# Deformable 3x3 convolution after an attention layer on one core: the middle tap of the sampling matmuls held once instead of twice, one more tile prepared ahead of a branch, and one of the two last stores issued by ScalarE

## The chip, the cores and the metric

One Trainium2 chip, one of its cores. The metric is the device time of one execution in microseconds (us), taken as the median of several runs. The engines named below are TensorE (PE in the profile; its weight loads are PEld), VectorE (DVE), ScalarE (ACT), GpSimd (POOL) and SyncE (SP), which issues most of the transfers.

## The reference

All data is float32. The input is one 64 x 64 image with 64 channels. Two layers are added to it, each behind a group normalisation. The first is an attention along one image axis with eight heads, with a layer norm in front and a sigmoid gate. The second, on which the change bears, is a deformable 3 x 3 convolution: an ordinary convolution yields two offsets and a mask for each of nine taps at each pixel, each tap is read by bilinear interpolation at its shifted place, and the nine samples of 64 channels are multiplied by a 576 x 64 matrix.

```
x = x + attention(gn(x))
y = gn(x)
off = conv3x3(y) + offset_bias              # 27 numbers for each pixel
g    = base + patch + off[:18]              # y and x of each of the 9 taps
mask = sigmoid(off[18:])
bil  = sum over 4 corners (w * y_padded[corner]) * mask     # 9 taps x 64 channels
x = x + bil.reshape(9 * 64) @ kernel.reshape(576, 64) + bias
```

## The kernel before

The 4096 pixels are 32 tiles of 128 pixels (`NT = 32`). Each engine has a program of its own in a fixed order written out by hand, and they meet at semaphores (`S["..."]`); nothing is reordered at run time except that weight loads run ahead of matmuls. Attention runs first, one tile per step. Then the statistics of the second normalisation, the offset convolution (`convolve`, in two halves `s_`, each of nine taps) and its transposes (`offsets`) follow, and then the sampling, which is where most of the change lies.

Sampling of tile j, if no offset is above two pixels, which holds for this input:

- VectorE builds the interpolation weights as dense tables. `weigh_lines` makes hat functions for groups of tiles (`HATS`: tiles 0 and 1, tiles 2 and 3, then groups of four). `windowed(j, b)` multiplies them out into `ws[:, b]`: 9 taps x 128 pixels, over 128 places of a window. `b` is one of two buffers.
- TensorE turns the nine 128 x 128 tables (`tables_T`) into banks 0 to 2 of PSUM, and ScalarE copies them into `wsT` (`tables`), three taps to a bank and a copy.
- TensorE multiplies the window of the image (`win`, loaded by SP into one of four buffers) with the tables: 16 matmuls for each tile (eight sub-windows `s_` and two halves `g`). Half g = 0 takes taps 0 to 4 into PSUM partitions 0 to 63, half g = 1 takes taps 4 to 8 into partitions 64 to 127. So the middle tap is computed for all pixels in both halves, and each matmul has 5 taps x 2 x 8 = 80 columns. ScalarE copies the result into `smp` (two copies of 320 columns).
- TensorE multiplies `smp` with the kernel `kwd` (10 matmuls with 64 columns: five slots `k`, two halves `h` of the pixels). Slot 0 of `kwd` is zero for the second half of the partitions, so that tap 4 counts once.
- VectorE adds the result to `Y` into `SQ` (`finish`), and SP stores `SQ` (`results`).

In TensorE's order a step t is: tables of tile t, sampling of tile t - 1, kernel product of tile t - 2. The tables of tiles 0 to 2 and the sampling of tile 0 are done before a flag (`beyond`) is known. It says whether some offset is too large. VectorE reduces all offsets to one number, TensorE transposes a column for it, VectorE compares, and each engine then loads the flag from memory and branches. Only behind the branch does the loop of steps go on.

Of the kernel before, what the change touches and what calls it, by code (L numbers as in the profile page):

```python
# [12 lines left out]
P = 128  # L13
N = 64
L = 64
C = 64
# [31 lines left out]
def build(nc, x, ln_g, ln_b, Wq, Wk, Wv, Wg, bg, Wo, bo, kern, bias, okern, obias, out):  # L48
    with ExitStack() as ctx:
# [53 lines left out]
        kw = sb("kw", [P, 5, C])  # L103
        kwd = sb("kwd", [P, LO, C])
        wof = sb("wof", [P, KS, 32])
# [38 lines left out]
        wsT = sb("wsT", [P, 2, KS, P])  # L144
        smp = sb("smp", [P, 2, LO, P])

# [62 lines left out]
        def live(t, lag):  # L209

            return not isinstance(t, int) or 0 <= t - lag < NT
# [10 lines left out]

        N_W, N_SMALL, N_PAD = 14, 13, 2 * YB
        PRE, PRE2 = 4, 8
# [9 lines left out]
        HATS = [(0, 2), (2, 4)] + [(j, j + 4) for j in range(4, NT, 4)]  # L234
        HALF = NT // 2

        def image(i):
# [9 lines left out]
        def columns_of(ap, r, s_):  # L247

            return ap[:].rearrange("p (r q s i) f -> p r s i q f", r=2, q=4, s=2)[:, r, s_]

        def slot(j):
# [17 lines left out]
        def _(sp):  # L269
# [15 lines left out]
            for q in range(4):  # L285
                smalls.append((obT[32 * q:32 * q + NOFF], obias.rearrange("(f o) -> f o", o=1)))
            smalls += [                       (kw[:, 0:4, :], kern.rearrange("a b c f -> (a b c) f")[0:512].rearrange("(q p) f -> p q f", p=P)),
                       (kw[0:C, 4, :], kern.rearrange("a b c f -> (a b c) f")[512:576])]
            for g, first in ((0, 0), (1, LO)):
                smalls.append((kwd[C * g:C * g + C, g:LO, :], kern.rearrange("a b c f -> c (a b) f")[:, first:first + LO - g, :]))  # L290
            assert len(smalls) == N_SMALL
# [42 lines left out]
            def results():  # L334
                for first, last in zip(RESULTS, RESULTS[1:]):
                    sp.wait_ge(S["fin"], last)
                    for h in range(2):
                        sp.dma_start(out_t[h][:, first:last], SQ[h * 64:h * 64 + 64, first:last, :]).then_inc(S["out_done"], 16)
                sp.wait_ge(S["out_done"], 2 * 16 * (len(RESULTS) - 1))
# [34 lines left out]
        def _(pool):  # L374
# [82 lines left out]
            pool.wait_ge(S["ws0_ok"], 1)  # L457
            nc.gpsimd.memset(kwd[C:P, 0, :], 0.0).then_inc(S["ws0_ok"], 1)
            pool.wait_ge(S["ws0_ok"], 2)

# [84 lines left out]
        def _(act):  # L545
# [82 lines left out]
            def tables(j, b):  # L628
                past(act, S["smp_ps"], j - 1)
                for a in range(3):  # L630
                    act.wait_ge(S["wsT_ps"], j * 3 + (a + 1))
                    nc.scalar.activation(wsT[:, b, 3 * a:3 * a + 3].rearrange("s k t -> s (k t)"), bank[a][:, 0:3 * P], ACT.Copy).then_inc(S["wsT_ok"], 1)  # L632

            def body(t, u):
                if live(t, 0) and t > 2:
                    tables(t, u % 2)
                if live(t, 1):
                    j, b = t - 1, (u - 1) % 2
                    act.wait_ge(S["smp_ps"], j + 1)
                    past(act, S["z_ok"], j - 1)  # L640
                    for h in range(2):
                        i = nc.scalar.activation(smp[:, b].rearrange("c k (r n) -> c (k r) n", r=2)[:, :, 32 * h:32 * h + 32],  # L642
                                                 bank[3 + h][:, 0:LO * 64].rearrange("c (m n) -> c m n", n=32), ACT.Copy)
                    i.then_inc(S["smp_ok"], 1)
# [35 lines left out]
            with act.Else():  # L680
                samples_T(0, 0)
                samples_T(1, 1)
                with act.Fori(0, NT // 2 - 1) as r:
                    for b in range(2):
                        samples_T(r * 2 + (2 + b), b)

        @block.vector
        def _(dve):
# [222 lines left out]
            def body(t, u):  # L911
                if live(t, 0):
                    if t > 2:
                        windowed(t, u % 2)
                    if t + 2 in [first for first, last in HATS] and t:
                        weigh_lines(HATS.index([g for g in HATS if g[0] == t + 2][0]))
                if live(t, 3):
                    finish(t - 3, 1 + u)
# [23 lines left out]
            weigh_lines(1)  # L942
            windowed(2, 0)
            dve.wait_ge(S["off_ok"], 2)
            nc.vector.tensor_reduce(far8[:, 0:1], off[:, 0:NT // 2, 0:2 * KS], AX.XY, ALU.max, apply_absolute_value=True).then_inc(S["far_ok"], 1)
# [88 lines left out]
        def _(pe):  # L1034
# [213 lines left out]
            def tables_T(j, b):  # L1248
                pe.wait_ge(S["ws_ok"], j + 1)
                past(pe, S["wsT_ok"], j * 3)  # L1250
                for k in range(KS):
                    i = nc.tensor.transpose(bank[k // 3][:, k % 3 * P:k % 3 * P + P], ws[:, b, k], ident[:])  # L1252
                    if k % 3 == 2:
                        i.then_inc(S["wsT_ps"], 1)

            def body(t, u):
                if live(t, 0) and t > 2:
                    tables_T(t, u % 2)
                if live(t, 1):
                    j, b, w = t - 1, (u - 1) % 2, (u - 1) % NW  # L1260
                    pe.wait_ge(S["wsT_ok"], j * 3 + 3)
                    pe.wait_ge(s_win[w], windows_in(t - 1, w))
                    past(pe, S["smp_ok"], j)
                    for s_ in range(SUB):
                        for g, k0 in ((0, 0), (1, KS - LO)):
                            i = nc.tensor.matmul(  # L1266
                                bank[3 + s_ // 4][C * g:C * g + C, 0:LO * 64].rearrange("c (k r n) -> c k r n", k=LO, r=2)[:, :, :, s_ % 4 * SH:s_ % 4 * SH + SH],
                                win[:, w, s_ * C:s_ * C + C],
                                wsT[:, b, k0:k0 + LO].rearrange("s k (r n) -> s k r n", r=2)[:, :, :, s_ * SH:s_ * SH + SH], start=True, stop=True)
                    i.then_inc(S["smp_ps"], 1)  # L1270
                if live(t, 2):
                    j, b = t - 2, (u - 2) % 2
                    pe.wait_ge(S["smp_ok"], j + 1)
                    past(pe, S["fin"], j - 1)
                    for k in range(LO):
                        for h in range(2):
                            i = nc.tensor.matmul(bank[6 + b][64 * h:64 * h + 64, 0:C], smp[:, b, k, 64 * h:64 * h + 64], kwd[:, k], start=(k == 0), stop=(k == LO - 1))  # L1277
                    i.then_inc(S["z_ok"], 1)
# [7 lines left out]
            pe.wait_ge(S["grow_ok"], 1)  # L1286
            convolve(1, (4, 0, 1, 2, 3))
            offsets(0)
            convolve(1, (5, 6, 7, 8)).then_inc(S["off_ps"], 1)
            tables_T(0, 0)  # L1290
# [3 lines left out]
            pe.wait_ge(S["off_ok"], 2)  # L1294
            body(1, 1)
            tables_T(2, 0)
            pe.wait_ge(S["far_ok"], 3)
            nc.tensor.transpose(bank[7][0:1, 256:256 + P], far[:], ident[:]).then_inc(S["farT_ok"], 1)

            def turn(j, b):  # L1300
# [52 lines left out]
```

## Time and profile before

| | us |
|---|---|
| median of 3 runs | 264.52 |
| lowest and highest run | 263.84 to 266.64 |
| the profiled execution, its own time | 264.27 |
| its span in the trace | 262.5 |
| busy in the span: TensorE, VectorE, ScalarE, GpSimd | 239.9 (91%), 180.6 (69%), 172.1 (66%), 68.5 (26%) |

The profiled execution is 0.25 us below the median, and 1.77 us of its time lie outside the span of the trace. Times in the rows below are us from the start of the span. A row of the timeline gives the start, how long the merged run of instructions took from its first start to its last end, engine, line, operation, tiles, shapes and count; in brackets stands the idle time before it and what ended it. float32 matmuls show as two records each, so that 16 matmuls are x32; a transpose is one record.

### The profile page before, as it was taken

The page shows a single profiled execution, that of the slowest core. Times are in us where ns is not written, and L with a number is a line of the kernel's source. Part 1 is how long each engine was busy: PE and PEld are TensorE (multiplying, and loading weights), DVE is VectorE, ACT ScalarE, POOL GpSimd, SP SyncE. Part 2 cuts the span into 40 slices and gives each one's busy share as a digit, 9 for nine tenths or more (in the row PEclk, how much of TensorE's full clock was granted, in tenths as well). Part 3 has the DMA queues.
Part 4 walks back from the last instruction along what each step waited for, and adds up shares of the span by engine and source line. Part 5 has one row for each costly group of instructions (what it writes and reads, how often), then busy time and mean ns, then how long its engine had stood idle before and what let it go on. Part 6 is the DMA issues. An engine that isn't in the chain of part 4 may idle for free.

```text
span 262.5 us, 13380 instructions
## 1 busy us (share of the span) xinstructions
PE 239.9 (91%) x5566; PEld 206.6 (79%) x5566; DVE 180.6 (69%) x643; ACT 172.1 (66%) x411; POOL 68.5 (26%) x230
## 2 busy tenths in 40 slices
PE   6798989999999999999989987599999999999993
PEld 6486768877787788888877756599999999999983
DVE  0477988888888887877876368757767575857420
ACT  1546778777877877788766427266677676766761
POOL 2004948600598318942236200000000000000000
PEclk9999999999999999999999999999999999999999
DMA  7730000001000010001000222222232222322352
GB/s 127 105 54 17 4 5 5 2 5 36 10 5 4 10 33 10 4 2 31 19 4 14 43 72 90 88 84 85 86 101 85 87 85 86 105 85 86 103 123 43
DMA packets 23911, 13.42 MB, mean 51 GB/s; under 512 B 19562, under 2 KB 19818, under 8 KB 23850
## 3 DMA queue, kind: packets, MB, share of 16 engines
q1 hardware_dynamic: 20682, 11.89, 17.3%
q10 hardware_dynamic: 3168, 0.66, 1.6%
q8 instruction: 45, 0.74, 1.3%
q14 instruction: 16, 0.13, 0.2%
HBM read 10.19 MB, written 2.34 MB: 48 GB/s over the span
## 4 chain that ended last, share of the span: by engine, by line
PE 74%; DVE 12%; ACT 4%; issue 4%; DMA 3%; DVEq 0%; SPq 0%; ACTq 0%
PE psum L1266 14%; PE psum L1252 13%; PE psum L1159 9%; PE psum L1277 7%; PE psum L1130 6%; PE psum L1086 5%; PE psum L1080 4%; PE psum L1140 4%; PE psum L1070 4%; ACT vv L585 3%; DMA X<-in_x 3%; PE psum L1237 2%; DVE mx L805 2%; PE psum L1038 2%; DVE ws L901 2%
## 5 line engine op out<-in xcount | busy, mean ns | idle before, releaser
L632 ACT ACTIVATE wsT<-psum 128x384 f32<-128x384 f32 x96 | 40.2, 492 | 13.6 <-PE psum L1252 13.6
L1266 PE MATMUL psum<-wsT,win 128*64 128x80 f32 x1024 | 42.5, 236 | 2.1 <-issue 1.8
L1266 PEld LDWEIGHTS psum<-wsT,win 128*64 128x64 f32 x1024 | 37.4, 137 | 7.6 <-ACT wsT L632 4.9
L1252 PE MATMUL psum<-ident,ws 128*128 128x128 f32 x288 | 38.5, 279 | 4.0 <-DVE ws L904 3.6
L642 ACT ACTIVATE smp<-psum 128x320 f32<-128x320 f32 x64 | 24.5, 435 | 22.3 <-PE psum L1266 22.3
L901 DVE TENSOR_TENSOR ws<-tg 128x144 f32<-128x144 f32 (+2 forms) x192 | 37.4, 264 | 0.3 <-PE psum L1252 0.2
L1252 PEld LDWEIGHTS psum<-ident,ws 128*128 128x128 f32 x288 | 30.9, 141 | 6.9 <-DVE ws L904 5.0
L1159 PE MATMUL psum<-xT,wqkg 64*128 64x128 f32 x384 | 30.0, 287 | 3.9 <-ACT vv L585 3.6
L922 DVE TENSOR_TENSOR SQ<-psum,Y 128x64 f32<-128x64 f32 x32 | 7.1, 223 | 34.7 <-PE psum L1277 34.7
L1159 PEld LDWEIGHTS psum<-xT,wqkg 64*128 64x128 f32 x384 | 24.7, 187 | 6.6 <-issue 5.7
L594 ACT ACTIVATE pr<-pr 128x512 f32<-128x512 f32 x32 | 20.2, 630 | 12.6 <-DVE pr L808 12.6
L805 DVE TENSOR_REDUCE mx<-psum 128x8 f32<-128x512 f32 x32 | 22.1, 691 | 6.8 <-PE psum L1130 6.6
L1277 PE MATMUL psum<-kwd,smp 128*64 128x64 f32 x640 | 24.1, 222 | 0.3 <-ACT smp L642 0.3
L808 DVE TENSOR_TENSOR pr<-psum,mx 128x512 f32<-128x512 f32 x32 | 22.1, 691 | 1.1
L585 ACT ACTIVATE vv<-psum 128x256 f32<-128x256 f32 x32 | 12.3, 383 | 15.0 <-PE psum L1140 15.0
L1277 PEld LDWEIGHTS psum<-kwd,smp 128*64 128x64 f32 x640 | 21.7, 138 | 0.4 <-ACT smp L642 0.4
L1094 PE MATMUL psum<-vv,pT 64*64 64x33 f32 x1024 | 20.9, 217 | 0.3 <-issue 0.2
L1094 PEld LDWEIGHTS psum<-vv,pT 64*64 64x64 f32 x1024 | 20.1, 134 | 1.0 <-issue 0.7
L1086 PE MATMUL psum<-ident,pr 128*128 128x128 f32 x128 | 19.3, 273 | 0.8 <-ACT pr L594 0.8
L575 ACT ACTIVATE tg<-psum,bgh 128x128 f32<-128x128 f32 x64 | 19.7, 364 | 0.0
L573 ACT ACTIVATE qk<-psum 128x512 f32<-128x512 f32 x32 | 18.6, 581 | 1.0 <-PE psum L1159 1.0
L1130 PEld LDWEIGHTS psum<-qk 32*64 32x64 f32 x1024 | 12.3, 131 | 8.6 <-issue 8.2
(157 smaller groups left out, 392.6 us busy)
## 6 DMA issues: line engine op xcount, KB each, us to landing
win<-padded SPq DMA_DIRECT2D x32, 128.0 KB
win<-padded SPq DMA_DIRECT2D x32, 124.0 KB
out<-SQ SPq DMA_DIRECT2D x6, 128.0 KB, 4.1
padded<-X SPq DMA_DIRECT2D x42, 16.0 KB
X<-in_x SPq DMA_DIRECT2D x2, 256.0 KB, 5.8
X<-in_x ACTq DMA_DIRECT2D x2, 256.0 KB, 5.9
padded<-X SPq DMA_DIRECT2D x16, 14.0 KB
out<-SQ SPq DMA_DIRECT2D x2, 96.0 KB, 2.3
```

Of the source, the lines that this page charges most:

```text
L632: nc.scalar.activation(wsT[:, b, 3 * a:3 * a + 3].rearrange("s k t -> s (k t)"), bank[a][:, 0:3 * P], ACT.Copy).then_inc(S["wsT_ok"], 1)
L642: i = nc.scalar.activation(smp[:, b].rearrange("c k (r n) -> c (k r) n", r=2)[:, :, 32 * h:32 * h + 32], bank[3 + h][:, 0:LO * 64].rearran ...
L805: nc.vector.tensor_reduce(mx[:, b].rearrange("p (h a) -> p h a", h=4), sc, AX.X, ALU.max).then_inc(S["mx_ok"], 1)
L808: nc.vector.tensor_tensor(pr[:, b].rearrange("p (a h k) -> p h a k", a=2, k=64), sc, mx[:, b].rearrange("p (h a) -> p h a", h=4).unsqueeze ...
L901: i = nc.vector.tensor_tensor(to, across.unsqueeze(3).to_broadcast([P, 3, TX, n]), down[:, :, y0:y0 + n].unsqueeze(2).to_broadcast([P, 3, ...
L1086: i = nc.tensor.transpose(pT_ps[:, hp * P:hp * P + P], pr[:, j % 2, hp * P:hp * P + P], ident[:])
L1094: i = nc.tensor.matmul(o_ps[64 * lh:64 * lh + 64, h2, hp * VW:(hp + 1) * VW], pT[rows_, j % 2, hp * P + lh * 64:hp * P + lh * 64 + 64], vv ...
L1130: i = nc.tensor.matmul(s_ps[toks, h, a * 64:a * 64 + 64], qk[rows_, b, 0, a, toks], qk[rows_, b, 1, a, toks], start=True, stop=True, tile_ ...
L1159: i = nc.tensor.matmul(bank[r][:, a * P:a * P + P], wqkg[rows_, a], xT[rows_, u % 4], start=True, stop=True)
L1252: i = nc.tensor.transpose(bank[k // 3][:, k % 3 * P:k % 3 * P + P], ws[:, b, k], ident[:])
L1266: i = nc.tensor.matmul(bank[3 + s_ // 4][C * g:C * g + C, 0:LO * 64].rearrange("c (k r n) -> c k r n", k=LO, r=2)[:, :, :, s_ % 4 * SH:s_ ...
L1277: i = nc.tensor.matmul(bank[6 + b][64 * h:64 * h + 64, 0:C], smp[:, b, k, 64 * h:64 * h + 64], kwd[:, k], start=(k == 0), stop=(k == LO - 1))
```

## The change

Four edits come together.

1. The tables are laid out in `wsT` as 18 blocks of 64 columns: taps 0 to 3, then tap 4 for the first half of the pixels, then taps 5 to 8, then tap 4 for the second half. Half g = 0 of the sampling takes the first nine blocks and half g = 1 the last nine, so that tap 4 is computed once for each pixel, and a matmul has 9 x 8 = 72 columns. ScalarE's three copies of `wsT` become two of 512 columns and one of 128 (`TURNS`), its copies of `smp` 288 columns. `kwd` has a sixth slot: the kernel product still has ten matmuls with 64 columns, and in its last pair both halves read the same block of `smp`, each against a kernel slot of which one half is zero. One more small load and one more clearing of half a slot go with that.
2. The tables of tile 3 (VectorE's `windowed(3, 1)` and TensorE's `tables_T(3, 1)`) and the sampling of tile 1 are put ahead of the branch.
3. The second half of the offset convolution runs two taps, not five, before the transposes of the first half's result, and seven after them.
4. Of the two stores of the last two tiles, ScalarE issues the second.

```diff
@@ -103,3 +103,3 @@
         kw = sb("kw", [P, 5, C])
-        kwd = sb("kwd", [P, LO, C])
+        kwd = sb("kwd", [P, LO + 1, C])
         wof = sb("wof", [P, KS, 32])
@@ -144,3 +144,3 @@
         wsT = sb("wsT", [P, 2, KS, P])
-        smp = sb("smp", [P, 2, LO, P])
+        smp = sb("smp", [P, 2, KS, 64])
@@ -222,3 +222,3 @@
-        N_W, N_SMALL, N_PAD = 14, 13, 2 * YB
+        N_W, N_SMALL, N_PAD = 14, 14, 2 * YB
         PRE, PRE2 = 4, 8
@@ -236,2 +236,5 @@
+
+        TURNS = (0, 1, 2, 3), (5, 6, 7, 8), (4,)
+
         def image(i):
@@ -250,2 +253,7 @@
+        def turned_at(b, a):
+
+            halves = wsT[:, b].rearrange("s k (r n) -> s (k r) n", r=2)
+            return halves[:, KS - 1::KS] if a == 2 else halves[:, KS * a:KS * a + KS - 1]
+
         def slot(j):
@@ -288,4 +296,5 @@
                        (kw[0:C, 4, :], kern.rearrange("a b c f -> (a b c) f")[512:576])]
-            for g, first in ((0, 0), (1, LO)):
-                smalls.append((kwd[C * g:C * g + C, g:LO, :], kern.rearrange("a b c f -> c (a b) f")[:, first:first + LO - g, :]))
+
+            kern_c = kern.rearrange("a b c f -> c (a b) f")
+            smalls += [(kwd[0:C, 0:LO, :], kern_c[:, 0:LO, :]), (kwd[C:P, 0:LO - 1, :], kern_c[:, LO:KS, :]), (kwd[C:P, LO, :], kern_c[:, LO - 1, :])]
             assert len(smalls) == N_SMALL
@@ -336,3 +345,4 @@
                     sp.wait_ge(S["fin"], last)
-                    for h in range(2):
+
+                    for h in range(2 if last < NT else 1):
                         sp.dma_start(out_t[h][:, first:last], SQ[h * 64:h * 64 + 64, first:last, :]).then_inc(S["out_done"], 16)
@@ -457,4 +467,5 @@
             pool.wait_ge(S["ws0_ok"], 1)
-            nc.gpsimd.memset(kwd[C:P, 0, :], 0.0).then_inc(S["ws0_ok"], 1)
-            pool.wait_ge(S["ws0_ok"], 2)
+            nc.gpsimd.memset(kwd[C:P, LO - 1, :], 0.0).then_inc(S["ws0_ok"], 1)
+            nc.gpsimd.memset(kwd[0:C, LO, :], 0.0).then_inc(S["ws0_ok"], 1)
+            pool.wait_ge(S["ws0_ok"], 3)
@@ -631,3 +642,3 @@
                     act.wait_ge(S["wsT_ps"], j * 3 + (a + 1))
-                    nc.scalar.activation(wsT[:, b, 3 * a:3 * a + 3].rearrange("s k t -> s (k t)"), bank[a][:, 0:3 * P], ACT.Copy).then_inc(S["wsT_ok"], 1)
+                    nc.scalar.activation(turned_at(b, a), bank[a][:, 0:len(TURNS[a]) * P].rearrange("s (m n) -> s m n", n=64), ACT.Copy).then_inc(S["wsT_ok"], 1)
@@ -641,4 +652,3 @@
                     for h in range(2):
-                        i = nc.scalar.activation(smp[:, b].rearrange("c k (r n) -> c (k r) n", r=2)[:, :, 32 * h:32 * h + 32],
-                                                 bank[3 + h][:, 0:LO * 64].rearrange("c (m n) -> c m n", n=32), ACT.Copy)
+                        i = nc.scalar.activation(smp[:, b, :, 32 * h:32 * h + 32], bank[3 + h][:, 0:KS * 32].rearrange("c (m n) -> c m n", n=32), ACT.Copy)
                     i.then_inc(S["smp_ok"], 1)
@@ -685,2 +695,4 @@
                         samples_T(r * 2 + (2 + b), b)
+            act.wait_ge(S["fin"], NT)
+            act.dma_start(out_t[1][:, RESULTS[-2]:NT], SQ[64:P, RESULTS[-2]:NT, :]).then_inc(S["out_done"], 16)
@@ -912,3 +924,3 @@
                 if live(t, 0):
-                    if t > 2:
+                    if t > 3:
                         windowed(t, u % 2)
@@ -943,2 +955,3 @@
             windowed(2, 0)
+            windowed(3, 1)
             dve.wait_ge(S["off_ok"], 2)
@@ -1250,22 +1263,24 @@
                 past(pe, S["wsT_ok"], j * 3)
-                for k in range(KS):
-                    i = nc.tensor.transpose(bank[k // 3][:, k % 3 * P:k % 3 * P + P], ws[:, b, k], ident[:])
-                    if k % 3 == 2:
-                        i.then_inc(S["wsT_ps"], 1)
+                for a, taps_ in enumerate(TURNS):
+                    for n, k in enumerate(taps_):
+                        i = nc.tensor.transpose(bank[a][:, n * P:n * P + P], ws[:, b, k], ident[:])
+                    i.then_inc(S["wsT_ps"], 1)
+
+            def samples(j, b, w):
+                pe.wait_ge(S["wsT_ok"], j * 3 + 3)
+                pe.wait_ge(s_win[w], windows_in(j, w))
+                past(pe, S["smp_ok"], j)
+                for s_ in range(SUB):
+                    for g in range(2):
+                        i = nc.tensor.matmul(
+                            bank[3 + s_ // 4][C * g:C * g + C, 0:KS * 32].rearrange("c (m n) -> c m n", n=32)[:, :, s_ % 4 * SH:s_ % 4 * SH + SH],
+                            win[:, w, s_ * C:s_ * C + C],
+                            wsT[:, b].rearrange("s k (r n) -> s (k r) n", r=2)[:, KS * g:KS * g + KS, s_ * SH:s_ * SH + SH], start=True, stop=True)
+                i.then_inc(S["smp_ps"], 1)
             def body(t, u):
-                if live(t, 0) and t > 2:
+                if live(t, 0) and t > 3:
                     tables_T(t, u % 2)
-                if live(t, 1):
-                    j, b, w = t - 1, (u - 1) % 2, (u - 1) % NW
-                    pe.wait_ge(S["wsT_ok"], j * 3 + 3)
-                    pe.wait_ge(s_win[w], windows_in(t - 1, w))
-                    past(pe, S["smp_ok"], j)
-                    for s_ in range(SUB):
-                        for g, k0 in ((0, 0), (1, KS - LO)):
-                            i = nc.tensor.matmul(
-                                bank[3 + s_ // 4][C * g:C * g + C, 0:LO * 64].rearrange("c (k r n) -> c k r n", k=LO, r=2)[:, :, :, s_ % 4 * SH:s_ % 4 * SH + SH],
-                                win[:, w, s_ * C:s_ * C + C],
-                                wsT[:, b, k0:k0 + LO].rearrange("s k (r n) -> s k r n", r=2)[:, :, :, s_ * SH:s_ * SH + SH], start=True, stop=True)
-                    i.then_inc(S["smp_ps"], 1)
+                if live(t, 1) and t > 2:
+                    samples(t - 1, (u - 1) % 2, (u - 1) % NW)
                 if live(t, 2):
@@ -1274,5 +1289,6 @@
                     past(pe, S["fin"], j - 1)
-                    for k in range(LO):
+                    for n in range(LO):
                         for h in range(2):
-                            i = nc.tensor.matmul(bank[6 + b][64 * h:64 * h + 64, 0:C], smp[:, b, k, 64 * h:64 * h + 64], kwd[:, k], start=(k == 0), stop=(k == LO - 1))
+                            k, at = (n, 2 * n + h) if n < LO - 1 else (n + h, 2 * n)
+                            i = nc.tensor.matmul(bank[6 + b][64 * h:64 * h + 64, 0:C], smp[:, b, at], kwd[:, k], start=(n == 0), stop=(n == LO - 1))
                     i.then_inc(S["z_ok"], 1)
@@ -1286,5 +1302,5 @@
             pe.wait_ge(S["grow_ok"], 1)
-            convolve(1, (4, 0, 1, 2, 3))
+            convolve(1, (4, 0))
             offsets(0)
-            convolve(1, (5, 6, 7, 8)).then_inc(S["off_ps"], 1)
+            convolve(1, (1, 2, 3, 5, 6, 7, 8)).then_inc(S["off_ps"], 1)
             tables_T(0, 0)
@@ -1294,6 +1310,8 @@
             pe.wait_ge(S["off_ok"], 2)
-            body(1, 1)
+            samples(0, 0, 0)
             tables_T(2, 0)
+            samples(1, 1, 1)
             pe.wait_ge(S["far_ok"], 3)
             nc.tensor.transpose(bank[7][0:1, 256:256 + P], far[:], ident[:]).then_inc(S["farT_ok"], 1)
+            tables_T(3, 1)
 
```

TensorE, the second half of the offset convolution (`img`), the transposes of its results (`offT`) and the first tables (`ws`). Before:

```order
L1237 MATMUL psum<-img,wofs 32x256 x112
L1245 MATMUL psum<-ident,offT 128x128 x4
L1237 MATMUL psum<-img,wofs 32x256 x32
L1252 MATMUL psum<-ident,ws 128x128 x9
L1245 MATMUL psum<-ident,offT 128x128 x4
```

Now:

```order
L1250 MATMUL psum<-img,wofs 32x256 x88
L1258 MATMUL psum<-ident,offT 128x128 x4
L1250 MATMUL psum<-img,wofs 32x256 x56
L1266 MATMUL psum<-ident,ws 128x128 x9
L1258 MATMUL psum<-ident,offT 128x128 x4
```

The transposes of the first offsets moved ahead of 24 matmuls, and the rest stands as it did.

TensorE around the branch, from the sampling of tile 0 on: rows with `ws` are the tables, with `wsT,win` the sampling, with `kwd,smp` the kernel product. Before:

```order
L1266 MATMUL psum<-wsT,win 64x10x8 x16
L1252 MATMUL psum<-ident,ws 128x128 x9
L1298 MATMUL psum<-ident,far 1x128
L1317 TENSOR_LOAD beyond
L1317 ISA x2
L1318 COMPARE_AND_BRANCH
L1266 MATMUL psum<-wsT,win 64x10x8 x16
L1277 MATMUL psum<-kwd,smp 64x64 x10
L1252 MATMUL psum<-ident,ws 128x128 x9
```

Now:

```order
L1275 MATMUL psum<-wsT,win 64x9x8 x16
L1266 MATMUL psum<-ident,ws 128x128 x9
L1275 MATMUL psum<-wsT,win 64x9x8 x16
L1315 MATMUL psum<-ident,far 1x128
L1266 MATMUL psum<-ident,ws 128x128 x9
L1335 TENSOR_LOAD beyond
L1335 ISA x2
L1336 COMPARE_AND_BRANCH
L1293 MATMUL psum<-kwd,smp 64x64 x10
L1275 MATMUL psum<-wsT,win 64x9x8 x16
L1293 MATMUL psum<-kwd,smp 64x64 x10
L1266 MATMUL psum<-ident,ws 128x128 x9
```

The sampling of tile 1 and the tables of tile 3 moved ahead of the branch, and every sampling matmul has 9 x 8 columns where it had 10 x 8.

VectorE ahead of the branch, from the end of `windowed` of tile 2 on: rows with `ws` are `windowed`, rows with `far` the reduction to the flag. Before:

```order
L904 TENSOR_SCALAR ws<-msk 128x9
L945 TENSOR_REDUCE far<-off 128x1
L947 TENSOR_REDUCE far<-off 128x1
L949 TENSOR_REDUCE far<-far 128x1
L961 TENSOR_REDUCE far<-psum 1x1
L963 TENSOR_SCALAR beyond<-far 1x1
```

Now:

```order
L916 TENSOR_SCALAR ws<-msk 128x9
L913 TENSOR_TENSOR ws<-tg 128x3x48
L913 TENSOR_TENSOR ws<-tg 128x3x6x4
L913 TENSOR_TENSOR ws<-tg 128x3x6x7
L913 TENSOR_TENSOR ws<-tg 128x3x6x5
L913 TENSOR_TENSOR ws<-tg 128x3x6x6 x2
L916 TENSOR_SCALAR ws<-msk 128x9
L958 TENSOR_REDUCE far<-off 128x1
L960 TENSOR_REDUCE far<-off 128x1
```

One more `windowed` stands between that of tile 2 and the reduction of the flag.

## Rows read from the trace of the kernel before

**Rows 1.** Windows, the steady stretch: length, busy of each engine, granted clock, DMA share.
```profile
171.84:246.17 74.33, 74.33 (x1530) 68.40 (x1526) 49.48 (x230) 50.55 (x126) 0.00 (x0) 1.00 0.28 89
```

**Rows 2.** Timeline, one steady step of TensorE and the start of the next.
```profile
171.84 1.20 PE L1252 MATMUL psum<-ident,ws 128*128 128x128 f32 x9
...
172.97 1.33 PE L1266 MATMUL psum<-wsT,win 128*64 128x80 f32 x32
...
174.13 0.75 PE L1277 MATMUL psum<-kwd,smp 128*64 128x64 f32 x20
...
174.81 1.21 PE L1252 MATMUL psum<-ident,ws 128*128 128x128 f32 x9
```

**Rows 3.** Timeline, TensorE, narrow windows cut out of that step.
```profile
173.09 1.21 PE L1266 MATMUL psum<-wsT,win 128*64 128x80 f32 x30
...
173.30 0.38 PE L1266 MATMUL psum<-wsT,win 128*64 128x80 f32 x6
...
174.18 0.69 PE L1277 MATMUL psum<-kwd,smp 128*64 128x64 f32 x18
...
174.13 0.34 PE L1277 MATMUL psum<-kwd,smp 128*64 128x64 f32 x6
```

**Rows 4.** Groups by line, 171.8 to 246.1: busy us, mean ns, idle before.
```profile
L632 ACT ACTIVATE wsT<-psum 128x384 f32<-128x384 f32 x75 | 31.4, 492 | 8.6 <-PE psum L1252 8.6
...
L1266 PEld LDWEIGHTS psum<-wsT,win 128*64 128x64 f32 x800 | 29.2, 137 | 4.2 <-ACT wsT L632 4.2
...
L642 ACT ACTIVATE smp<-psum 128x320 f32<-128x320 f32 x52 | 19.9, 435 | 15.8 <-PE psum L1266 15.8
```

**Rows 5.** Timeline, 146 to 170, offset convolution to the first step behind the branch.
```profile
146.65 6.41 PE L1237 MATMUL psum<-img,wofs 64*32 64x256 f32 x224
...
151.05 0.47 ACT L649 ACTIVATE offT<-psum,obc 128x256 f32<-128x256 f32 x1 [2.75 <-PE psum L1237]
...
152.99 0.65 PE L1245 MATMUL psum<-ident,offT 128*128 128x128 f32 x4
...
155.86 0.47 ACT L649 ACTIVATE offT<-psum,obc 128x256 f32<-128x256 f32 x1 [1.67 <-PE psum L1237]
...
156.85 0.48 DVE L927 TENSOR_SCALAR offT<-psum,obc 128x256 f32<-128x256 f32 x1
...
160.68 1.18 DVE L901 TENSOR_TENSOR ws<-tg 128x144 f32<-128x144 f32 x6
...
161.77 0.17 DVE L904 TENSOR_SCALAR ws<-msk 128x9 f32<-128x9 f32 x1
...
163.66 0.14 DVE L963 TENSOR_SCALAR beyond<-far 1x1 int32<-1x1 f32 x1
164.92 0.90 DVE L878 TENSOR_TENSOR tg<-off,taps 128x216 f32<-128x216 f32 x2 [1.12 <-issue]
...
168.86 1.20 PE L1252 MATMUL psum<-ident,ws 128*128 128x128 f32 x9 [1.89 <-DVE ws L904]
```

**Rows 6.** Timeline, last of the small loads, and GpSimd's first work behind them.
```profile
17.70 1.27 SPq L295 DMA_DIRECT2D kwd<-in_L_conv_kernel  x2
...
26.24 0.73 POOL L416 TENSOR_TENSOR Y<-X,ab 128x256 f32<-128x256 f32 x1
```

**Rows 7.** Timeline, VectorE's tables behind one `weigh_lines`, and TensorE's use of them.
```profile
215.75 0.17 DVE L904 TENSOR_SCALAR ws<-msk 128x9 f32<-128x9 f32 x1
...
216.44 1.20 PE L1252 MATMUL psum<-ident,ws 128*128 128x128 f32 x9
```

**Rows 8.** The end: timeline; page, part 6 (KB each, us from issue to landing).
```profile
258.57 0.23 DVE L922 TENSOR_TENSOR SQ<-psum,Y 128x64 f32<-128x64 f32 x1 [0.86 <-PE psum L1277]
258.82 1.57 SPq L338 DMA_DIRECT2D out<-SQ  x2
...
out<-SQ SPq DMA_DIRECT2D x2, 32.0 KB, 2.2
...
wv<-in_L_conv_Wv ACTq DMA_DIRECT2D x4, 32.0 KB, 5.8
```

## Prediction

> **What bounds the kernel now.** I read the shares of busy time first, and then looked where they hold. TensorE is busy for 91% of the span, but the share that counts is that of the sampling. In the windows of 171.84 to 246.17 us TensorE is busy for the whole 74.33 us, VectorE for 49.48 and ScalarE for 50.55, and the granted clock is full throughout [rows 1]. So in these 25 steps only TensorE's own time counts. The timeline of one step shows what fills it: tables from 171.84, sampling from 172.97, kernel product from 174.13, the next tables at 174.81 [rows 2]. That is 1.13 + 1.16 + 0.68 = 2.97 us for a tile. The reader is to see that each part starts when the one before has been fed in, not when it has ended.
>
> Two stretches are bound by something else. Between the offset convolution and the first full step a chain runs through VectorE: transposes of the offsets, hat functions, tables, the reduction to the flag, the branch, hat functions of tiles 4 to 7, tables of tile 3. TensorE stands idle at the end of it for 1.89 us until VectorE has written `ws` [rows 5]. At the end the last stores decide [rows 8].
>
> **The change part by part.** The sum is made against the profiled execution's 264.27 us.
>
> *Fewer columns.* First the pace, from windows of two lengths cut out of one step. 30 sampling records last 1.21 us and 6 of them 0.38; the two records of each half run side by side as a pair, so 12 pairs more take 0.83 us, or 69 ns a pair at 80 columns. The kernel product has 18 records in 0.69 and 6 in 0.34, so 6 pairs more take 0.35, or 58 ns a pair at 64 columns [rows 3]. 72 columns lie between. On the straight line between the two they give 63.6 ns, in proportion to 80 columns 62.3; I take 63, a saving of 6.3 ns. A tile has 16 pairs: 0.10 us. Tiles 3 to 31 are sampled in full steps or in the serial end, 29 of them: 2.9 us. Bounds: 5.5 to 6.9 ns a pair give 2.55 to 3.2 us; wider, nothing at all, and 5.2 us if a pair fell to the 58 ns of the kernel product. The kernel product keeps ten matmuls of 64 columns and costs the same.
>
> What speaks against the saving is the weight load, which the change leaves at 64 columns for each matmul: PEld is busy for 29.2 us on this line alone in the steady stretch [rows 4]. The Trainium skill, TensorE: Matmul & The Clock Gate, section Back-to-back issue gap, says that the spacing in a stream of weight loads and matmuls is set by both together; if the loads alone set it, this part would give 0 in place of 2.9 us. The kernel product loads the same 64 columns at 58 ns a pair [rows 3], so here the loads have not set the 69; this rule is the second rival below.
>
> *Does TensorE stay the bound at 2.87 us a step?* ScalarE copies `wsT` in 31.4/25 = 1.26 us and `smp` in 19.9/26 = 0.77 for each tile, 2.03 together [rows 4]. The new copies move as many table columns, 2 x 512 + 128. Its first copy starts one transpose later (about 0.11 us) and its last is short; nothing waits for it within 0.8 us. VectorE is closest where `weigh_lines` falls into a step. Its tables are ready at 215.75 + 0.17 = 215.92, TensorE takes them at 216.44 [rows 7]: 0.52 us of slack, counted over two steps. Two steps become 0.2 shorter, so 0.3 is left. If this cover were gone, seven groups would cost a few tenths each.
>
> *The start.* Three edits act on one chain. (a) The transposes of the offsets start behind two taps, not five. 14 taps take 6.41 us, 0.43 a tap less the last drain, so they can start 1.3 us earlier than 152.99; ScalarE's half of their input is ready at 151.05 + 0.47, so it doesn't hold them up [rows 5]. The end of the convolution stays, since its work is only split otherwise. So VectorE's first tables are done 1.3 us earlier, but its next item, `offT` of the second half, needs the end of the convolution. ScalarE gets it at 155.86, VectorE takes it now at 156.85: it can gain 0.99 there, and what follows moves by this [rows 5]. (b) `windowed` of tile 3 ahead of the flag adds 161.77 + 0.17 - 160.68 = 1.26 us to VectorE, and behind it on VectorE stand the reduction, the flag and the branch of all engines. So the flag comes 1.26 - 0.99 = 0.27 later; TensorE's sampling of tile 1, now ahead of its transpose for the flag, I put at another 0.05. The flag is written at about 163.66 + 0.32 = 164.0 and VectorE goes on at 164.92 + 0.32 = 165.24. (c) From there to TensorE's next tables it takes 168.86 - 164.92 = 3.94 us now, hat functions and one `windowed`, and it will take this again with one `finish` more (0.15): 169.3 [rows 5]. But these are the tables of tile 4. Now TensorE turns tile 4 at 171.84 [rows 2], one step after tile 3. Gain 2.5 us. TensorE has kernel product, sampling and kernel product to do meanwhile, 0.68 + 1.06 + 0.68 = 2.4 us from about 165.4, and is ready at 167.8; ScalarE's tables of tile 3 come behind the branch and are needed by the sampling of tile 3 only, a microsecond behind 169.3. SP's loads of windows 4 and on wait for the flag too and start 0.3 later, several us ahead of their use. Bounds: 1.3 if the convolution's split yields nothing (0.99 lost) and the flag waits 0.2 more for TensorE; 2.8 if the flag comes no later than now.
>
> *The end.* Sampling and copy of tiles 30 and 31 follow each other serially, with copies of 288 columns: (492 - 435)/64 = 0.9 ns a column [rows 4], two copies of 32 columns less, two tiles: 0.1 us. The two last stores are issued one after the other in 1.57 us from 258.82, and one lands 2.2 us behind its issue [rows 8]. Issued side by side, the second starts some 0.64 us earlier: 0.64. Bounds: 1.57/2 = 0.8 if its own issue shortens too; below, a loss of 2.9, since the 32 KB loads that ScalarE issued early on took 5.8 us to land [rows 8], behind other traffic that the end doesn't have; I take the value of the same store. The Trainium skill, DMA: Bandwidth & Descriptors, section Rules for kernel authors, calls two transfers to disjoint partition halves not worth it, as they share the same engines and serialize, and grants a second issuer only the issue time. By the first half of this the term would be 0, by the second the 0.64.
>
> *At nothing.* One more small load and one more clearing. The loads are issued until 17.70 + 1.27 = 18.97, and one more ends 0.63 later; GpSimd waits for them and starts behind them at 26.24 [rows 6]. So there are 6.6 us for a landing that takes 5.8 at worst [rows 8]. If that cover fails, GpSimd's normalised tiles come some tenths later. The clearing lies in a stretch where GpSimd, busy for 26% of the span, has nothing due.
>
> Sum: 264.27 - 2.5 - 2.9 - 0.1 - 0.64 = 258.1 us. The profiled execution lies 0.25 below the median of its kernel, within the spread of the runs, so I leave it at 258.1.
>
> **The rivals.** First, the flag is late. The split gives nothing, or TensorE reaches the transpose for the flag late; then the start gains 1.3 only: 259.3. For it: the flag's chain gets 1.26 us of new work with only 0.99 to pay for it. Against: both items of the split are in the rows.
>
> Second, weight loads pace the sampling, and narrower streams just wait for them: 264.27 - 2.5 - 0.1 - 0.64 = 261.0. For it: PEld's share. Against: 58 ns with the same loads.
>
> Third, a pair falls to the 58 ns of the kernel product: 258.1 - 2.3 = 255.8. That 72 columns should flow as fast as 64 has little for it.
>
> Fourth, slower: ScalarE becomes the bound, because it now writes and reads blocks of 64 and 32 columns in another layout, the short copy in two separate blocks. It decides from the point at which its 2.03 us a tile exceed 2.97 + 0.11 (the other gains, 3.2 us, spread over 29 tiles), that is if the copies take over 1.5 times as long. At twice, 4.06 us a tile, the time is 264.27 - 3.2 + 29 x 1.09 = 293. Against: the `smp` copies already write blocks of 32 at 435 ns for 320 columns, no dearer a column than the `wsT` copies in one piece, 492 for 384 [rows 4].
>
> Fifth, ScalarE's store lands as late as its early loads: 258.1 + 0.64 + 2.9 = 261.6.
>
> **How the numbers follow.** Forecast 258.1 (257.3 to 258.9): 0.66. Late flag 259.3: 0.14. Weight loads 261.0: 0.08. As fast as 64 columns 255.8: 0.05. Late store 261.6: 0.03. Slower by ScalarE: 0.02. The rest, 0.02, is spread about. The range from 256.5 to 260.2 leaves out the weight loads, the late store, ScalarE and the fast pairs. A measurement of this kernel can tell about 1%, 2.6 us, from no change. All but the slow case lie at or below 261.9; since 261.6 and 261.0 are close to it, I give 0.93 to faster, 0.05 to within 1%, 0.02 to slower.
>
> **What would show it.** In the changed profile: full steps of 2.87 us, with tables and kernel product at 1.13 and 0.68 as now and sampling at 1.06; 30 sampling records in about 1.12 us; the transposes of the offsets at 151.7; the flag at 164.0; the tables of tile 4 at 169.3 and no idle time of TensorE behind them; two stores issued at the same time, the last landing 2.2 to 2.3 us later. Wrong would be: sampling at 1.16 as now (weight loads), idle time ahead of the tables every fourth step (VectorE), tables of tile 4 after 170.3 (late flag).

## The result, and the profile after

| | before | after |
|---|---|---|
| median, us | 265.22 (4 runs) | 260.41 (4 runs, 260.08 to 260.89) |
| profiled execution, us | 264.27 | 260.48 |
| span of the trace, us | 262.5 | 258.7 |

The ratio of the times is 0.985, with a 95% interval of 0.9815 to 0.9885. (The median before has one more run in it than the 264.52 of the table above.) The kernel became faster, as forecast, but by 3.8 us between the two profiled executions where 6.2 were forecast, and 260.41 lies above the range, which ended at 260.2.

The start came out as worked out. The timeline of the offset convolution to the first step behind the branch, after:

```profile
151.83 0.66 PE L1258 MATMUL psum<-ident,offT 128*128 128x128 f32 x4
...
155.80 0.48 DVE L939 TENSOR_SCALAR offT<-psum,obc 128x256 f32<-128x256 f32 x1
...
163.79 0.14 DVE L976 TENSOR_SCALAR beyond<-far 1x1 int32<-1x1 f32 x1
...
165.05 0.90 DVE L890 TENSOR_TENSOR tg<-off,taps 128x216 f32<-128x216 f32 x2 [1.12 <-issue]
...
169.13 1.20 PE L1266 MATMUL psum<-ident,ws 128*128 128x128 f32 x9 [1.65 <-DVE ws L916]
```

The transposes start at 151.83 in place of 152.99, VectorE's `offT` at 155.80 in place of 156.85, and the flag comes 0.13 later, at 163.79 [rows 5]. The tables at 169.13 are those of tile 4; before, they came at 171.84 [rows 2]. So 2.7 us are gained here.

A step of TensorE in the first half of the sampling, after, answers to [rows 2]:

```profile
206.46 1.20 PE L1266 MATMUL psum<-ident,ws 128*128 128x128 f32 x9
...
207.59 1.22 PE L1275 MATMUL psum<-wsT,win 128*64 128x72 f32 x32
...
208.64 0.75 PE L1293 MATMUL psum<-kwd,smp 128*64 128x64 f32 x20
...
209.32 1.21 PE L1266 MATMUL psum<-ident,ws 128*128 128x128 f32 x9
```

1.13 + 1.05 + 0.68 = 2.86 us: the sampling is 0.11 shorter and the rest is as before. But this holds only up to the sampling of tile 17. The windows from the first full step to there, and from there on (length, busy of TensorE, weight loads, VectorE, ScalarE, GpSimd, granted clock, DMA share), answer to [rows 1]:

```profile
172.00:209.32 37.32, 37.32 (x797) 34.19 (x793) 26.82 (x122) 25.57 (x66) 0.00 (x0) 1.00 0.28 91
209.32:246.20 36.88, 36.36 (x745) 32.84 (x741) 23.91 (x116) 24.42 (x63) 0.00 (x0) 1.00 0.29 91
```

The 13 steps of the first window last 2.87 us each. In the second the 12 steps from the tables at 209.32 to those at 244.88 last 2.96 each, at the same full clock. What TensorE waits for shows late in the timeline:

```profile
242.62 1.25 ACT L643 ACTIVATE wsT<-psum 128x512 f32<-128x512 f32 x3 [0.52 <-PE psum L1266]
243.12 1.10 PEld L1275 LDWEIGHTS psum<-wsT,win 128*64 128x64 f32 x32 [0.29 <-issue]
...
246.79 1.10 PEld L1275 LDWEIGHTS psum<-wsT,win 128*64 128x64 f32 x32 [0.94 <-ACT wsT L643]
...
252.60 1.22 PE L1275 MATMUL psum<-wsT,win 128*64 128x72 f32 x32 [1.09 <-DMA win<-padded]
```

The sampling starts up to 0.2 us late at most of these tiles, 0.8 at tile 29, whose window lands 3.67 us behind the one before, and the last one waits 1.09. The brackets name "issue" in one row, ScalarE's `wsT` in the next and the window load in the last. The first two names mislead: the `wsT` that the sampling needs is copied a whole step ahead of it. The trace's records of when each window's loads were complete settle it (us):

| window | before: issued, landed, sampling starts | after: issued, landed, sampling starts |
|---|---|---|
| 4 | 164.82, 170.77, 175.94 | 164.96, 171.16, 173.13 |
| 12 | 189.21, 195.70, 199.73 | 185.92, 195.42, 196.12 |
| 17 | 204.07, 210.71, 214.60 | 200.25, 210.37, 210.46 |
| 18 | 207.05, 213.71, 217.57 | 203.12, 213.33, 213.42 |
| 28 | 236.78, 243.67, 247.30 | 232.50, 243.06, 243.15 |
| 31 | 245.70, 253.42, 255.53 | 241.39, 252.51, 252.60 |

After, every sampling from tile 17 on starts 0.09 us behind the landing of its window. And the windows land at nearly the same times in both kernels, some 3.0 us apart from window 4 to 31 (81.35 us for 27 after, 82.65 before), though they are issued up to 4.3 us earlier. So the loads go at some 3.0 us a window in both, the pace of TensorE's old step.

The end, after; the last lines are the page's table of DMA issues (KB each, us from issue to landing), answering to [rows 8]:

```profile
255.48 0.23 DVE L934 TENSOR_TENSOR SQ<-psum,Y 128x64 f32<-128x64 f32 x1 [0.81 <-PE psum L1293]
255.73 0.70 ACTq L697 DMA_DIRECT2D out<-SQ  x1
...
out<-SQ SPq DMA_DIRECT2D x1, 32.0 KB, 2.0
out<-SQ ACTq DMA_DIRECT2D x1, 32.0 KB, 2.2
```

From the end of the last addition to the end of the span it is 258.7 - 255.71 = 3.0 us, where it was 262.5 - 258.80 = 3.7.

### The profile page after: what moved, and what is told of

It is laid out like the page before. It is cut to its first block, busy times and chain, and to the rows that moved or that the text cites. A ratio compares the mean times of both kernels' runs of the same rounds, so it can differ in the third digit from the quotient of the medians.

```text
span 258.7 us, 13382 instructions
## 1 busy us (share of the span) xinstructions
PE 237.4 (92%) x5566; PEld 203.6 (79%) x5566; DVE 180.8 (70%) x643; ACT 170.2 (66%) x411; POOL 69.0 (27%) x231
## 4 chain that ended last, share of the span: by engine, by line
PE 70%; DVE 12%; DMA 7%; issue 5%; ACT 4%; SPq 0%; DVEq 0%; ACTq 0%
PE psum L1275 12%; PE psum L1266 11%; PE psum L1172 9%; PE psum L1143 6%; PE psum L1293 6%; PE psum L1099 5%; PE psum L1093 4%; DMA win<-padded 4%; PE psum L1153 4%; PE psum L1083 4%; ACT vv L596 3%; DMA X<-in_x 3%; DVE mx L817 2%; PE psum L1250 2%; PE psum L1051 2%
## 5 line engine op out<-in xcount | busy, mean ns | idle before, releaser
L643 ACT ACTIVATE wsT<-psum 128x512 f32<-128x512 f32 (+1 forms) x96 | 40.2, 492 | 17.1 <-PE psum L1266 17.0
L1275 PE MATMUL psum<-wsT,win 128*64 128x72 f32 x1024 | 39.1, 229 | 2.2 <-DMA win<-padded 1.1
L1275 PEld LDWEIGHTS psum<-wsT,win 128*64 128x64 f32 x1024 | 34.8, 137 | 7.9 <-issue 6.9
L653 ACT ACTIVATE smp<-psum 128x288 f32<-128x288 f32 x64 | 22.8, 408 | 17.7 <-PE psum L1275 15.7
```

Source lines behind the costliest of these rows:

```text
L643: nc.scalar.activation(turned_at(b, a), bank[a][:, 0:len(TURNS[a]) * P].rearrange("s (m n) -> s m n", n=64), ACT.Copy).then_inc(S["wsT_ok" ...
L653: i = nc.scalar.activation(smp[:, b, :, 32 * h:32 * h + 32], bank[3 + h][:, 0:KS * 32].rearrange("c (m n) -> c m n", n=32), ACT.Copy)
L1275: i = nc.tensor.matmul(bank[3 + s_ // 4][C * g:C * g + C, 0:KS * 32].rearrange("c (m n) -> c m n", n=32)[:, :, s_ % 4 * SH:s_ % 4 * SH + S ...
```

## The experiments

The theory: a window comes in two loads, of 64 and of 62 rows with 2 KB each, and the second is slow, at about 3 us, because few of the 16 DMA engines share it. It paces the sampling as soon as TensorE could go faster. There are two rivals: one of the computing engines slows from tile 18 on; or the loads are issued too late for want of buffers.

**Split of the 62-row load**, all else as in the changed kernel:

```diff
-                for g, n in ((0, 64), (1, 62)):
-                    sp.dma_start(win[g * 64:g * 64 + n, b], ...).then_inc(s_win[b], 16)
+                for r0, n in ((0, 64), (64, 32), (96, 30)):
+                    g, r = r0 // 64, r0 % 64
+                    sp.dma_start(win[r0:r0 + n, b], ...).then_inc(s_win[b], 16)
```

> The changed kernel, with the second window load of each tile (62 rows) issued as two loads of 32 and 30 rows; all else as it is. Theory (the 62-row load paces the sampling at 2.97 to 3.0 us a window): TensorE no longer waits for windows, the step stays at 2.865 us to the last tile, and the time falls by 2.6 us, from 260.4 to 257.8. Rival one (the step grows from tile 18 on because TensorE, VectorE or ScalarE slow down): no change, 260.4. Rival two (a load lands late because its buffer comes free too late): no gain from splitting, 260.4, or a little more for one more issue a tile.

257.18 us (256.93 to 259.61, 6 runs), ratio to the kernel before 0.974 (0.9693 to 0.9788). This is faster than both kernels, by 3.2 us than the changed one. TensorE is busy without a gap from tile 5's tables to those of tile 31, and the DMA share, a mean over 16 engines, rises:

```profile
171.15:245.70 74.55, 74.55 (x1590) 68.36 (x1586) 50.92 (x238) 51.14 (x131) 0.00 (x0) 1.00 0.36 97
```

The 27 steps from the tables of tile 4 to those of tile 31 last 2.868 us in the mean. Windows land 3.0 to 4.4 us after their issue and, from window 3 on, over 5 us ahead of their use. The first rival falls: no engine slowed of itself. About 0.7 us of the 3.2 have another source: in the profiled executions the offset convolution starts at 146.07 us here and at 146.78 in the changed kernel, and up to there the two are the same program.

**Six buffers in place of four** (`NW = 6`, loads as they are):

> The changed kernel with six window buffers in place of four, loads as they are. Theory (the loads follow each other without a gap at 2.97 to 3.0 us a window, whenever they are issued): no gain, 260.4 within 0.4, the last window lands at about 252.5 us as now. Rival two (too few buffers, the issue comes too late): the waits of the sampling go, 257.8.

260.61 us (260.23 to 260.87, 4 runs), as the theory says. The last window is issued 3.5 us earlier than in the changed kernel, at 237.86, and lands at 252.55 in place of 252.51. A queue that never runs empty isn't emptied sooner by being filled sooner, and the second rival falls.

**The columns undone, the rest kept** (80 columns, three equal copies, five kernel slots):

```diff
-        TURNS = (0, 1, 2, 3), (5, 6, 7, 8), (4,)
+        TURNS = (0, 1, 2), (3, 4, 5), (6, 7, 8)
...
-                    for g in range(2):
-                            wsT[:, b].rearrange("s k (r n) -> s (k r) n", r=2)[:, KS * g:KS * g + KS, ...]
+                    for g, k0 in ((0, 0), (1, KS - LO)):
+                            wsT[:, b, k0:k0 + LO].rearrange("s k (r n) -> s k r n", r=2)[...]
```

> The changed kernel with the sampling back at 80 columns a matmul (the middle tap in both halves, three equal copies of the tables, five kernel slots); tile 3's tables and tile 1's sampling ahead of the branch, the split of the offset convolution and ScalarE's store stay. Theory (windows at 2.97 to 3.0 us a tile pace the changed kernel): the fewer columns are worth almost nothing there, so 0.4 us more than the changed kernel, 260.8. Rival one (TensorE's own pace decides): the columns are worth what full steps of 2.865 in place of 2.97 us give, 2.9 us, so 263.3.

260.84 us (260.4 to 263.56, 4 runs). Beside the 260.41 of the full change, the fewer columns are worth 0.4 us in the kernel as changed, within what can't be told from nothing. All of its steps last 2.97 us, and no sampling waits for a window.

**The same with the load split:**

> The changed kernel with the window load split in 32 and 30 rows and the sampling back at 80 columns. With the loads out of the way TensorE's own pace should count, and the columns be worth their 0.106 us a tile in 29 tiles and 0.1 at the end: 3.1 us more than the split kernel (257.2), 260.3. If something else than the loads had eaten the columns' gain, 257.5 to 258.

261.21 us (260.43 to 261.92, 4 runs), 4.0 more than the split kernel. Of this 0.6 lies ahead of the full steps (the tables of tile 4 start at 168.92 here and at 168.29 there), and 0.4 of it was there already when the offset convolution began, up to which both run alike (146.47 and 146.07). From these tables to the end of the span it is 90.06 us and 86.90, a difference of 3.16. So the columns are worth some 3.2 us once the loads let them.

**The kernel before with the load split:**

> The kernel before, with the 62-row load issued as loads of 32 and 30 rows. Theory: in the kernel before TensorE's step (2.97 us) and the window loads (2.97 to 3.0) go at the same pace and no sampling waits, so nothing changes: equal to the kernel before within 0.4 us. If the loads were already slowing TensorE there in a way that its idle times don't show, this would be faster by over 1 us.

264.9 us beside 264.42, ratio 1.0013 (0.9978 to 1.0049). The loads cost the kernel before nothing.

**The 62 rows in two loads of 31** (the split kernel with `(64, 31), (95, 31)`):

> The changed kernel with the 62-row load issued as two loads of 31 rows, so as many loads as in the split kernel but with a number of rows that has no divisor but itself. If the number of rows sets how many of the DMA engines share a load, and such loads go to the same one, the 62 rows queue up on one engine: 5 to 6 us a window, 330 to 345 us in all. If more and smaller loads alone were what helped the split kernel, 257.

340.97 us (one run). Windows land 5.53 us apart. More and smaller loads alone don't help; it is the number of rows. A 2 KB row takes an engine 84 ns (the median of these packets in the kernel before). If one engine carries the two loads of 31 rows and its 4 of the 64, that is 66 x 84 ns = 5.54 us; if two engines share 62 rows, each with 31 + 4, it is 2.94. Both fit what was measured, 5.53 and 2.97.

Two more records of the traces agree. In the steady stretch of the changed kernel (212 to 242 us) exactly two packets of 2 KB are under way in 67% of the time; in this run (200 to 320) exactly one in 82%; in the split kernel (200 to 240) it is none in 34% and more than ten in 27%. The traces also have a time for each part of a load that is done. Window 16 of the changed kernel has 16 such times for its 64 rows, 14 of them between 199.53 and 199.83 and two only at 204.31 and 204.70, and then two for the 62 rows, at 206.97 and 207.37. So two parts finish late in either load, as they would if two engines carried the 62 rows beside their share of the 64. In this run 15 of the 16 come by 237.21 and the last at 244.33, and the two loads of 31 have one each, at 246.89 and 249.56.

The Trainium skill, DMA: Bandwidth & Descriptors, section Why a DMA increments its semaphore by 16 and not by 1, says that a load runs on the largest number of engines up to 16 that divides its slowest dimension, and that these are the lowest-numbered ones: 2 engines for 62 rows, 1 and the same one for 31, 16 and 15 for 32 and 30. The three runs agree with it in how many engines share a load; which numbers they have no record here shows.

**The tables of tile 3 and the sampling of tile 1 back behind the branch**, with the load split:

```diff
-            windowed(3, 1)
...
-            samples(1, 1, 1)
...
-            tables_T(3, 1)
```

(and the bounds of the loops as before)

> The split kernel with tile 3's tables and tile 1's sampling back behind the branch; columns, split of the convolution and ScalarE's store stay. Tables of tile 4 then come one full step behind those of tile 3, at about 167.9 + 2.87 = 170.75 in place of 169.13 us: 1.6 us more, 258.8.

259.98 us (258.68 to 260.24, 4 runs), 2.8 more than the split kernel instead of 1.6. The 1.2 are explained by the trace. TensorE's timeline behind the branch:

```profile
163.44 1.22 PE L1276 MATMUL psum<-wsT,win 128*64 128x72 f32 x32 [1.79 <-issue]
164.47 0.78 PE L1294 MATMUL psum<-kwd,smp 128*64 128x64 f32 x20
167.21 1.21 PE L1267 MATMUL psum<-ident,ws 128*128 128x128 f32 x9 [1.97 <-DVE ws L918]
168.35 2.19 PE L1276 MATMUL psum<-wsT,win 128*64 128x72 f32 x32
170.32 1.28 PE L1294 MATMUL psum<-kwd,smp 128*64 128x64 f32 x20
171.53 1.25 PE L1267 MATMUL psum<-ident,ws 128*128 128x128 f32 x9
```

and the windows around it, the granted clock in the third place from the end:

```profile
160.00:166.00 6.00, 3.11 (x62) 2.71 (x62) 4.20 (x14) 2.46 (x7) 0.00 (x0) 1.00 0.47 127
166.00:172.00 6.00, 4.79 (x65) 4.50 (x66) 2.80 (x17) 1.97 (x5) 0.00 (x0) 0.72 0.23 59
172.00:178.00 6.00, 6.00 (x127) 5.53 (x126) 4.20 (x19) 3.93 (x10) 0.00 (x0) 1.00 0.31 86
```

The sampling at 168.35 lasts 2.19 us in place of 1.22: after idle times of 1.79 and 1.97 us TensorE runs at the lower of its two clock levels (1.2 instead of 2.4 GHz) for a while. This step lasts 4.32 us instead of 2.87, so 1.45 are lost. The fall doesn't come in every execution: the one with a mean granted clock of 1.00 took 258.68 us, where 258.8 was expected, and the three at 0.991 to 0.993 took 259.9 to 260.24.

**The convolution's split undone**, with the load split: `convolve(1, (4, 0, 1, 2, 3))` ahead of the transposes.

> The split kernel with five taps again ahead of the transposes of the first offsets. The prediction put the split of the convolution at 0.99 us of a chain that ends at TensorE's tables of tile 4: 1.0 us more, 258.2, and the flag a microsecond later than 163.8. If the branch of TensorE hides part of it, less.

258.04 us (257.88 to 258.13, 4 runs), 0.9 more, as expected. Its flag is written at 164.52, and at 163.09 in the split kernel; the tables of tile 4 start at 169.71 and 168.29. Of these 1.4 us 0.5 comes back at the end, where it is 2.63 us from the last addition to the end of the span and 3.09 in the split kernel.

**The columns alone on the kernel before**, with loads, branch, convolution and stores as there:

> The kernel before with the fewer columns alone: sampling at 72 columns with all that goes with it; the tables of tile 3 and the sampling of tile 1 behind the branch, five taps ahead of the transposes, both last stores on SP; window loads not split. In the kernel before the last windows land 2.1 to 3.7 us ahead of their sampling. Theory: the columns alone, 3.1 us, use this lead up only in the last two tiles, where some 0.9 us are lost to waits: 2.2 us less than the kernel before, 262.2. If the columns were worth little on any schedule, 264.

262.24 us (260.51 to 264.04, 10 runs), ratio 0.9918 (0.988 to 0.9956). The number is the expected one, but not by the expected way. The only wait for a window is 0.8 us, ahead of the last sampling. Another 1.6 us are lost in two steps behind the branch that last 3.98 and 3.32 us instead of 2.86, at a granted clock of 0.85 and 0.87, behind idle times of 1.76 and 2.01 us. With this delay the loads have more lead, 6.74 us at window 4 where it is 5.17 in the kernel before. How the columns alone do without the clock's fall is not shown: the mean granted clock is 0.987 to 0.993 in all ten runs.

**Both last stores on SP**, with the load split:

> The split kernel with both last stores issued by SP again. The prediction put ScalarE's store at 0.64 us: 257.8 against 257.2, and in the trace 3.7 us from the last addition to the end of the span in place of 3.0 to 3.1.

257.99 us (257.59 to 259.38, 4 runs), 0.8 more. In the traces the last addition is 3.62 us ahead of the end of the span, and 3.09 in the split kernel: 0.53. This stretch scatters by as much: over all the traces it is 2.6 to 3.4 us where ScalarE issues the second store and 3.2 to 3.9 where SP issues both. The means, 3.0 and 3.6, differ by 0.6.

## Why the prediction was wrong

The direction was right, and most terms came out at their size. From the profiled executions and the runs with the load split:

| term | forecast, us | measured, us |
|---|---|---|
| start | 2.5 | 2.7 (tables of tile 4 at 169.13 for 171.84) |
| columns, with the shorter copies at the end | 3.0 | 3.16 (80 against 72 columns with the load split) |
| store on ScalarE | 0.64 | 0.7 (0.53 with the load split) |
| waits for windows | none | -2.75 |
| sum | 6.1 | 3.8 |

The waits are the difference between 42.14 us from the sampling of tile 17 to that of tile 31 in the changed kernel and 39.39 us in the split one. That the measured 260.41 lies near the 261.0 of the weight loads is chance, since their mechanism isn't what happened.

The step that failed is the one headed "Does TensorE stay the bound at 2.87 us a step?". It went through ScalarE and VectorE and stopped there. Both answers hold: ScalarE's copies take 1.26 and 0.71 us a tile, and VectorE has the 0.3 us of slack that were worked out (tables ready at 211.73 + 0.17 = 211.90, taken at 212.19):

```profile
211.73 0.17 DVE L916 TENSOR_SCALAR ws<-msk 128x9 f32<-128x9 f32 x1
...
212.19 1.21 PE L1266 MATMUL psum<-ident,ws 128*128 128x128 f32 x9
```

The fourth party to each step, the window load, was dismissed in the part on the start, with "SP's loads of windows 4 and on [...] start 0.3 later, several us ahead of their use". That compares the time of issue, not of landing, and looks at the first window, not at the pace. The sum put this wait at nothing, and it took 2.75 us, because the windows land some 3.0 us apart and the step was to last 2.87. The lead, from landing to sampling, was 5.2 us at window 4 before and 2.1 at window 31. After the change 2.0 are left at window 4, as the sampling starts 2.8 earlier and the window lands 0.4 later, and the columns take 0.1 more with each tile, together more than there was. The start alone just fits: it and the store without the columns gain 3.6 us (264.42 to 260.84), and window 31 lands 0.14 us ahead of its sampling. The columns alone would take 27 x 0.106 = 2.9 us by window 31, where the lead was 2.1; run by themselves they waited 0.8.

None of the rivals is this case. Of those named, the late flag didn't come: it was 0.13 later, and the split of the convolution gave its share (0.9 us by undoing it). Weight loads don't pace the sampling: with 64 columns of weights as before, a sampling takes 1.05 us in place of 1.16. The Trainium skill, TensorE: Matmul & The Clock Gate, section Back-to-back issue gap, has both set the spacing together; here, with the weight loads unchanged, the spacing got shorter with the streamed columns. A pair didn't fall to the kernel product's pace either, with 0.106 us a tile and not 0.17. ScalarE's copies in blocks cost the same, 492 ns for 384 columns before, and 595, 595 and 285 for the new sizes, in the mean 492. ScalarE's store landed 2.2 us behind its issue, not 5.8, and the store of the other half lost nothing beside it (2.0), so what was saved is time of issue, 0.53 to 0.7 us where 0.64 was forecast.

The hint in the profile before was the DMA share of 0.28 in a stretch where little but windows moves [rows 1]. It reads as a queue with room, and it is a mean over 16 engines. A second hint stood in the same trace: the time from issue to landing grew from 5.8 us at window 8 to 6.9 at window 28 and 7.7 at window 31. With the rows spread evenly the same bytes give a share of 0.36 and land in 3.0 to 4.4 us, in place of 10 to 11 in the second half of the changed kernel.

## What to carry to other kernels

Before a step of the bounding engine is made shorter, list everything that recurs once a step, the loads included, and set each one's pace, not its lead at the start, against the new step. For a load the pace is the distance between two landings when they queue up, and it follows from rows per engine; a row count like 62 left most of the 16 engines idle here, and the mean share looked low. Two edits that draw on the same slack are to be counted against it together.

## What the runs showed of the hardware that was not expected

Windows of 64 + 62 rows of 2 KB land 2.97 us apart (the median) while they queue, windows of 64 + 31 + 31 rows 5.53 us apart, and those of 64 + 32 + 30 rows land within 3.0 to 4.4 us of their issue.

TensorE's granted clock fell to 0.72 in a stretch of 6 us at and behind idle times of 1.79 and 1.97 us with 72 columns a matmul, and to 0.85 and 0.87 in two stretches at and behind 1.76 and 2.01. In the profiled execution of the kernel before, with 80 columns, idle times of 1.76 and 1.89 us stand in the same place and the clock stayed at 1.00:

```profile
165.07 1.33 PE L1266 MATMUL psum<-wsT,win 128*64 128x80 f32 x32 [1.76 <-issue]
166.20 0.78 PE L1277 MATMUL psum<-kwd,smp 128*64 128x64 f32 x20
168.86 1.20 PE L1252 MATMUL psum<-ident,ws 128*128 128x128 f32 x9 [1.89 <-DVE ws L904]
```

Other executions of the kernel before have the fall too, as far as the mean granted clock of a run tells. It is at most 0.993 in 42 of the 60 runs of kernels that leave the sampling of tile 1 behind the branch, and in 5 of the 30 of kernels that have it ahead, leaving out the one with loads of 31 rows. After the change only one idle time, of 1.65 us, is left there. That the work ahead of the branch keeps the clock up fits these numbers; the means don't say where in a run the clock fell, so it isn't shown.
